# Results' rows numbered by partition, the last sums as products with the identity, and 71 blocks in place of 72

## The chip, the cores and the metric

The kernel runs on one core of a Trainium2 chip. The metric is the device time of one execution in microseconds; the median of several runs counts. One further execution was recorded by the hardware profiler; all rows come from it. The engines are PE (TensorE), DVE (VectorE), ACT (ScalarE), POOL (GpSimd) and SP (SyncE, which here issues most of the transfers).

## What is computed

One layer of a transformer over 32 sequences of 256 tokens, 128 wide: attention with 8 heads and 2 groups of keys, a layer norm, then a mixing block and a mixture of 8 experts of which each token takes two, then a last layer norm. Cut to what matters here:

```python
x = _layernorm(x + attention(x))                       # 32 x 256 x 128
# mixing and experts
n = layer_norm(x, g1, be1)
x = x + n + (n @ mix_w + mix_b)                        # kept as the residual: x12
n = layer_norm(x, g2, be2)
probs = softmax(n @ router_w)                          # 8 experts
topw, topi = top_k(probs, 2)
h = silu(n @ w1[e] + b1[e])                            # 128 -> 512
y = h @ w2[e] + b2[e]                                  # 512 -> 128
x = x + topw[0] * y[first expert] + topw[1] * y[second expert]
out = _layernorm(x)
```

## The kernel before

**Stages.** The first stage goes over the 32 sequences and does attention, both norms, the mixing and the router. For each token it leaves the residual in SBUF (`x12`, 128 partitions x 64 tiles x 128) and writes the normed row twice, once for each chosen expert, with an indirect DMA of POOL into a queue in HBM (`queue_scratch`, one region for each expert). A row has 132 floats: the 128 values, the token's number (column D, filled once at the start by a ramp in `rows_all`, L480), the first expert and the two weights. Then DVE plans the blocks: each expert's queue is cut into blocks of 256 rows. There are 16384 rows in all, so at most 64 + 7 blocks are needed; the kernel has a fixed number, `BLOCKS` = 72 (L95), and those not needed are read from spare rows that are all padding, whose token number lies outside the result, so that nothing of them is written.

**The expert stage** (L828 to L879 on PE) goes over the blocks. SP loads a block of 256 rows as two rows for each partition (`xb`, L425), four blocks in flight. PE turns it (`rows_to_columns`, L840), multiplies by w1 in three fp32r products for each quarter (L852 to L854), ACT applies silu (L980), PE multiplies by w2 in fp32 (L864), DVE adds b2 and scales by the weight (L1292, L1298), and POOL writes 2 x 128 rows with two indirect DMAs (L573) to `y_scratch`, where each token has one row for its first and one for its second expert. The row's place is `dest`, worked out by DVE from the token number in the block's row. PE runs its steps in the order up products of block i, transposes of block i+2, down products of block i-1.

**The last stage** goes over 16 pairs of sequences (512 tokens, `RT` = 4 tiles of 128). For each pair:

- SP (L432 to L443), in the step i: load both rows sets of y of the pair i+1 into `yv` (two DMAs of 256 KB, L437) when the buffer is free, then wait for ACT's end of pair i-1 and store its `o_sb` (L441). There are two buffers of `yv`.
- DVE (L1304 to L1322): `acc1` = yv[0] + x12 (L1310), `acc` = acc1 + yv[1] (L1314, which waits until ACT has read `acc` two pairs ago), four bn_stats (L1317), four bn_aggr (L1320).
- POOL (L586 to L592): variance + eps, power -0.5, mean times that, sign.
- ACT (L999): four times `o_sb` = acc x scale + bias.

PE has no part in it. SP begins the stage after all of POOL's scatters have landed (L429). `in_fours` (L69) writes every loop: some steps written out, a hardware loop of four steps a turn, and the last four steps and the tail written out.

A token's row in `y_scratch` is its number, 128 * tile + partition. A partition of a pair therefore has four rows that lie 128 rows apart, and `yv` is loaded in pieces of one row, 512 B. A partition of a block has the queue rows p and 128 + p, in pieces of 528 B.

Of the kernel before, what the change touches and what calls it, by code (L numbers as in the profile page):

```python
# [10 lines left out]
ALU = mybir.AluOpType  # L11
ACT = mybir.ActivationFunctionType
AX = mybir.AxisListType

P = 128
# [7 lines left out]
EXPERTS = 8  # L23
# [32 lines left out]
def wait(eng, sem, value):  # L56

    if not isinstance(value, int) or value > 0:
        eng.wait_ge(sem, value)


def wait_apart(eng, sem, value, apart):

    if not isinstance(value, int) or value > 0:
        eng.wait_ge(sem, value)
        eng.sem_inc(apart)


def in_fours(eng, count, step, before=1, after=1, first=1):  # L69

    for i in range(-before, 4 * first):
        step(Item(0, i, count))
    if first < count // 4 - 1:
        with eng.Fori(first, count // 4 - 1) as j:
            for off in range(4):
                step(Item(j, off, count))
    for i in range(count - 4, count + after):
        step(Item(0, i, count))


def build(nc, x, wq, wk_down, wv_down, wk_up, wv_up, wo, g1, be1, mix_w, mix_b, g2, be2, router_w, w1, b1, w2, b2, out):
# [10 lines left out]
    pair_t = out.rearrange("b t d -> (b t) d").rearrange("(n t p) d -> n p t d", n=NB // 2, p=P)  # L92
    TOKENS = NB * T
    REGION = TOKENS + BLOCK
    BLOCKS = 2 * TOKENS // BLOCK + EXPERTS  # L95
    SPARE = EXPERTS * REGION
    assert BLOCKS % 4 == 0
    queue_d = nc.dram_tensor("queue_scratch", [SPARE + EXPERTS * BLOCK, ROW], F32).ap()
    y_d = nc.dram_tensor("y_scratch", [2 * TOKENS, D], F32).ap()
    sums_d = nc.dram_tensor("sums_scratch", [REP, GROUPS, T], F32).ap()  # L100
    recips_d = nc.dram_tensor("recips_scratch", [REP, GROUPS, T], F32).ap()
    y_t = y_d.rearrange("(k n t p) d -> n p k t d", k=2, n=NB // 2, p=P)

    with ExitStack() as ctx:

# [3 lines left out]
        def sb(name, shape, dt=F32, part=None):  # L109
            return (part or stay).enter_context(nc.sbuf_tensor(name, shape, dt))  # L110

        def sem(name):
# [139 lines left out]
        dest = sb("dest", [P, 4, 2], U32)  # L252
        yb = sb("yb", [P, 4, 2, D])
        yv = sb("yv", [P, 2, 2, RT, D])
        acc1 = sb("acc1", [P, RT, D])
        acc = sb("acc", [P, 2, RT, D])
        st3 = sb("st3", [P, RT, 6])
        mv3 = sb("mv3", [P, 2, RT, 2])
        ve3 = sb("ve3", [P, RT])
        r3 = sb("r3", [P, 2, RT])  # L260
# [9 lines left out]
                 "plan_dve fold_pe fold_act fold_dve apart_pool apart_pe apart_dve apart_sp "  # L270
                 "xb_in0 xb_in1 xb_in2 xb_in3 t_done zt_done zt_lo_done w1_hi_moved up_done silu_done "
                 "down_done y_read y_scaled dest_done y_sent0 y_sent1 y_sent2 y_sent3 "
                 "yv_in0 yv_in1 fin_dve fin_pool fin_act o_out0 o_out1").split()
        S = {n: sem(n) for n in names}
        xq_in = [S["xq_in0"], S["xq_in1"]]
        xr_in = [S["xr_in0"], S["xr_in1"]]
# [19 lines left out]
        silu_done, down_done, y_read, dest_done = (S[n] for n in "silu_done down_done y_read dest_done".split())  # L296
        y_scaled, zt_lo_done, w1_hi_moved = S["y_scaled"], S["zt_lo_done"], S["w1_hi_moved"]
        fold_pe, fold_act, fold_dve = S["fold_pe"], S["fold_act"], S["fold_dve"]
        fin_dve, fin_pool, fin_act = (S[n] for n in "fin_dve fin_pool fin_act".split())

        A_DVE, A_POOL, B_DVE, B_POOL = 5, 6, 6, 5

        R_DVE = 30
        FIN = 2 + 2 * RT
        QUEUED = 16 * 2 * RT
        PLAN = 15
        SET_DVE = 17
# [46 lines left out]
        def _(sp):  # L354
# [63 lines left out]
            def step(i):  # L418
                c, p = i, i.slot
                if c.exists():  # L420
                    row = sp.value_load(rows_i[0:1, bass.ds(c.n(1), 1)], min_val=0, max_val=SPARE + (EXPERTS - 1) * BLOCK)

                    wait_apart(sp, t_done, c.n(1, -3), S["apart_sp"])
                    wait_apart(sp, dest_done, c.n(5, -15), S["apart_sp"])
                    sp.dma_start(xb[:, p], queue_d[bass.ds(row, BLOCK), :].rearrange("(m p) d -> p m d", p=P)  # L425
                                 ).then_inc(xb_in[p], 16)

            in_fours(sp, BLOCKS, step, before=0, after=0)
            for p in range(4):  # L429
                sp.wait_ge(y_sent[p], 32 * BLOCKS // 4)  # L430

            def step(i):  # L432
                c, p = i.shift(1), i.shift(1).parity
                if c.exists():
                    wait(sp, fin_dve, c.n(FIN, 2 - 2 * FIN))
                    for k in range(2):
                        sp.dma_start(yv[:, p, k], y_t[c.n(1)][:, k]).then_inc(yv_in[p], 16)  # L437
                c, p = i.shift(-1), i.shift(-1).parity
                if c.exists():
                    wait(sp, fin_act, c.n(RT, RT))  # L440
                    sp.dma_start(pair_t[c.n(1)], o_sb[:, p]).then_inc(o_out[p], 16)  # L441
# [7 lines left out]
        def _(pool):  # L449
# [3 lines left out]
            def ramp(t, pattern, start=0, by_row=0):  # L453
                const(pool.iota(t, pattern=pattern, base=start, channel_multiplier=by_row,
                                allow_small_or_imprecise_dtypes=True))
# [21 lines left out]
                                     base=-1, pattern=[[1, P]], channel_multiplier=-1))  # L477
            const(pool.memset(pad_rows[:, :, D:D + 1], NOWHERE))

            ramp(rows_all[:, :, D], [[P, TILES]], by_row=1)  # L480
            pool.wait_ge(const_ready, 19)
            const(pool.tensor_copy(ident_bf[:], ident[:]))
            pool.wait_ge(const_ready, 20)
# [114 lines left out]
        def _(pe):  # L598
# [279 lines left out]

            in_fours(pe, BLOCKS, step, before=2, after=1)  # L879


        @block.scalar
        def _(act):
# [109 lines left out]
            def step(i):  # L993
                c, p = i, i.parity
                if c.exists():
                    wait(act, fin_pool, c.n(4, 4))
                    wait(act, o_out[p], c.uses() - 16)
                    for t in range(RT):
                        nc.scalar.activation(o_sb[:, p, t], acc[:, p, t], ACT.Identity, bias=nb3[:, p, t:t + 1],  # L999
                                             scale=r3[:, p, t:t + 1]).then_inc(fin_act, 1)  # L1000

            in_fours(act, NB // 2, step, before=0, after=0)
# [3 lines left out]
        def _(dve):  # L1006
# [185 lines left out]
            def step(b):  # L1192
                even = b.parity == 0
                maxes(b, 1)
                subtract(b, 1)
                second_stats(b.shift(-4))
                latents(b.shift(-2))
                if even:
                    route(b.pair_shift(-3), 2, 17)
                else:  # L1200
                    route(b.pair_shift(-3), 20, R_DVE)

                maxes(b.shift(1), 0)
                subtract(b.shift(1), 0)
                second_norm(b.shift(-3), b)
                first_norm(b.shift(-2), b)
                router(b.shift(-4), b)
                first_stats(b.shift(-2))
                reciprocals(b.shift(-1))
                if even:  # L1210
                    route(b.shift(1).pair_shift(-3), 17, 20)
                else:
                    route(b.shift(1).pair_shift(-3), 0, 2)
# [90 lines left out]
            def step(i):  # L1304
                c, p = i, i.parity
                if not c.exists():
                    return
                wait(dve, yv_in[p], c.uses(32))
                wait(dve, fin_dve, c.n(FIN, -1))
                v.tensor_tensor(acc1[:], yv[:, p, 0], x12[:, bass.ds(c.n(RT), RT), :], ALU.add).then_inc(fin_dve, 1)  # L1310

                wait(dve, fin_act, c.n(RT, -RT))
                wait(dve, fin_dve, c.n(FIN, 1))
                v.tensor_tensor(acc[:, p], acc1[:], yv[:, p, 1], ALU.add).then_inc(fin_dve, 1)  # L1314
                wait(dve, fin_dve, c.n(FIN, 2))
                for t in range(RT):
                    v.bn_stats(st3[:, t], acc[:, p, t]).then_inc(fin_dve, 1)  # L1317
                wait_apart(dve, fin_dve, c.n(FIN, 2 + RT), S["apart_dve"])
                for t in range(RT):
                    v.bn_aggr(mv3[:, p, t], st3[:, t]).then_inc(fin_dve, 1)  # L1320

            in_fours(dve, NB // 2, step, before=0, after=0)  # L1322

# [23 lines left out]
```

## Time and profile before

| | us |
|---|---|
| median of 3 runs | 892.85 (892.7 to 898.46) |
| profiled execution, its own time | 894.62 |
| its span, first to last instruction | 892.9 |

| engine | busy us | share |
|---|---|---|
| PE | 706.7 | 79% |
| DVE | 610.8 | 68% |
| ACT | 543.1 | 61% |
| POOL | 496.2 | 56% |

In 40 slices of the span, each digit the busy tenths of a slice:

```profile
PE   5799699989999999999897640899999999992000
DVE  2345378787788888988876646567767677774664
PEclk9979799999999999999999555899999999996555
```

The first half is the attention stage (to about 490 us), then come the last rows of the queues, the plan and the first load of a block (to about 560), then the expert stage (PE full, to about 810), then the last stage, in which PE is idle and its granted clock (PEclk, in tenths of full speed) stands at half. In the transfers, the page has 72 loads of xb of 132 KB, 32 loads of yv of 256 KB and 144 scatters to `y_scratch`. An idle time in a row stands with what ended it, behind "<-".

### The profile page before, as it was taken

What the parts mean: (1) busy time and instruction counts of PE and PEld (TensorE: products, weight loads), DVE (VectorE), ACT (ScalarE), POOL (GpSimd) and SP (SyncE); (2) the same over time, 40 slices, a digit from 0 to 9 for tenths busy, and PEclk for the clock granted to TensorE, in tenths of its full rate; (3) what the DMA queues carried; (4) which work ended last, traced back from release to release, by engine and by line L of the source; (5) the groups of instructions that cost most, each with busy time, mean ns of one, the idle gap of its engine ahead of it and who ended that gap; (6) DMA issues with size and microseconds to landing.
All of it is one profiled execution on the core that took longest, in us unless ns stands there. A gap on an engine that the chain in (4) does not pass through costs nothing.

```text
span 892.9 us, 28912 instructions
## 1 busy us (share of the span) xinstructions
PE 706.7 (79%) x8257; PEld 627.5 (70%) x8258; DVE 610.8 (68%) x2211; ACT 543.1 (61%) x1359; POOL 496.2 (56%) x728
## 2 busy tenths in 40 slices
PE   5799699989999999999897640899999999992000
PEld 4577577777777777777775640899999999992000
DVE  2345378787788888988876646567767677774664
ACT  1456477767777777777775120676767676761433
POOL 2002253766777777777667766255555555555454
PEclk9979799999999999999999555899999999996555
DMA  4005411221212112122111103222222222222664
GB/s 124 19 26 155 110 52 35 64 68 47 66 52 70 55 55 67 49 67 67 51 56 55 39 28 95 71 76 77 71 74 81 72 77 66 78 69 77 177 187 130
DMA packets 95484, 66.00 MB, mean 74 GB/s; under 512 B 19778, under 2 KB 84905, under 8 KB 95416
## 3 DMA queue, kind: packets, MB, share of 16 engines
q1 hardware_dynamic: 86712, 48.09, 19.5%
q0 software_dynamic: 8704, 17.06, 5.8%
q8 instruction: 35, 0.57, 0.3%
q14 instruction: 33, 0.27, 0.1%
HBM read 41.18 MB, written 24.97 MB: 74 GB/s over the span
## 4 chain that ended last, share of the span: by engine, by line
PE 41%; DVE 19%; issue 14%; DMA 10%; POOL 6%; SPq 5%; ACT 3%; DVEq 1%; POOLq 0%; ACTq 0%
PE bank L864 14%; PE scores L853 4%; PE scores L852 4%; PE scores L854 4%; DMA rec_bc<-recips_scratch 4%; PE bank L671 3%; DMA recips_scratch<-recips 3%; SPq L386 2%; DVE negm L1047 2%; POOL queue_scratch L513 2%; DMA yv<-y_scratch 2%; PE bank L840 2%; ACT diff L910 2%; PE scores L646 2%; DVE st L1089 2%
## 5 line engine op out<-in xcount | busy, mean ns | idle before, releaser
L573 POOL DMA_INDIRECT y_scratch<-yb,dest x144 | 140.1, 973 | 120.5 <-DVE gate_b L1276 94.5
L980 ACT ACTIVATE hT<-scores,b_cur 128x256 f32<-128x256 f32 x288 | 113.2, 475 | 75.7 <-PE scores L854 74.6
L900 ACT ACTIVATE probsT<-bank 128x512 f32<-128x512 f32 x192 | 113.3, 607 | 55.7 <-PE bank L671 55.1
L864 PE MATMUL bank<-w_sb,hT 128*128 x1152 | 140.2, 275 | 0.0
L864 PEld LDWEIGHTS bank<-w_sb,hT 128*128 128x128 f32 x1152 | 134.2, 192 | 0.0
L671 PE MATMUL bank<-ident,diff 128*128 128x128 f32 x768 | 120.5, 288 | 0.0
L910 ACT ACTIVATE diff<-scores,negm 128x256 f32<-128x256 f32 x320 | 107.0, 434 | 19.1 <-DVE negm L1047 17.6
L1046 DVE TENSOR_REDUCE negm<-scores 128x4 f32<-128x1024 f32 x64 | 78.2, 1222 | 41.8 <-PE scores L656 41.6
L671 PEld LDWEIGHTS bank<-ident,diff 128*128 128x128 f32 x768 | 86.6, 145 | 19.4 <-issue 12.5
L529 POOL TENSOR_TENSOR cen<-a_sb,mv 128x256 f32<-128x256 f32 x32 | 19.8, 620 | 130.0 <-DVE mv L1092 120.7
L852 PE MATMUL scores<-zT_hi,w_cur 128*128 128x256 f32 x288 | 87.7, 305 | 0.0
L646 PE MATMUL scores<-k_sb,q_sb 32*128 32x256 f32 x512 | 48.5, 448 | 47.0 <-ACT diff L910 46.1
L853 PE MATMUL scores<-zT_lo,w_cur 128*128 128x256 f32 x288 | 81.8, 284 | 0.0
L854 PE MATMUL scores<-zT_hi,w_cur 128*128 128x256 f32 x288 | 81.4, 283 | 0.0
L513 POOL DMA_INDIRECT queue_scratch<-rows_all,slots x64 | 67.4, 1053 | 21.7 <-issue 21.2
L513 POOL DMA_INDIRECT queue_scratch<-stage,slots x64 | 67.8, 1059 | 20.6 <-issue 20.6
L686 PE MATMUL bank<-probsT,v_sb 128*32 128x256 f32 (+1 forms) x1024 | 67.5, 336 | 0.8 <-DVE logits L1081 0.8
L1282 DVE CAST w_cur<-w_sb 128x512 fp32r x72 | 32.7, 454 | 51.4 <-issue 26.0
L690 PE MATMUL bank<-probsT,ones_col 128*32 128x256 f32 (+1 forms) x1024 | 65.3, 327 | 0.0
L646 PEld LDWEIGHTS scores<-k_sb,q_sb 32*128 32x128 f32 x512 | 22.2, 191 | 60.1 <-issue 60.1
L999 ACT ACTIVATE o_sb<-acc,nb,r 128x128 f32<-128x128 f32 x64 | 26.3, 482 | 56.4 <-POOL nb L592 56.4
L926 ACT COPY ys<-bank 128x512 f32<-128x512 f32 x64 | 38.4, 601 | 30.0 <-PE bank L690 30.0
(197 smaller groups left out, 1775.3 us busy)
## 6 DMA issues: line engine op xcount, KB each, us to landing
xb<-queue_scratch SPq DMA_DIRECT2D x72, 132.0 KB, 2.2
rec_bc<-recips_scratch SPq DMA_DIRECT2D x128, 64.0 KB
yv<-y_scratch SPq DMA_DIRECT2D x32, 256.0 KB, 3.2
xq<-in_L_attn_x SPq DMA_DIRECT2D x32, 128.0 KB
xr<-in_L_attn_x SPq DMA_DIRECT2D x32, 128.0 KB
out<-o_sb SPq DMA_DIRECT2D x16, 256.0 KB, 2.2
y_scratch<-yb,dest POOLq DMA_INDIRECT x144
queue_scratch<-pad_rows SPq DMA_DIRECT2D x16, 132.0 KB, 2.6
```

Of the source, the lines that this page charges most:

```text
L513: pool.indirect_dma_start(out=queue_d, out_offset=bass.IndirectOffsetOnAxis(ap=slots[:, q.parity, k, t:t + 1], axis=0), in_=row, in_offset ...
L573: pool.indirect_dma_start(out=y_d, out_offset=bass.IndirectOffsetOnAxis(ap=dest[:, p, m:m + 1], axis=0), in_=yb[:, p, m, :], in_offset=Non ...
L646: mm(X[:, r, 0:T], q_sb[lat, p, g, P:T], k_sb[lat, p, g, :], start=True, stop=False, skip_group_check=True)
L671: ins = tr(o[:, r * P:(r + 1) * P], diff[:, g, r, at:at + P], ident[:])
L852: mm(o, hi, zT_hi[:, p], start=True, stop=False)
L853: mm(o, hi, zT_lo[:, p], start=False, stop=False)
L854: ins = mm(o, lo, zT_hi[:, p], start=False, stop=True)
L864: ins = mm(bank[4 + p][:, m * P:(m + 1) * P], hT[:, p, f, m * P:(m + 1) * P], w2_sb[:, bass.ds(e, 1), f, :].rearrange("p e d -> p (e d)"), ...
L900: nc.scalar.activation(probsT[:, g, f].rearrange("p r k -> p (r k)"), ring(f"f{f}", g, c)[:], ACT.Exp).then_inc(exp_done, 1)
L910: ins = nc.scalar.activation(diff[:, g, r, at:at + n], X[:, r, at:at + n], ACT.Identity, bias=negm[:, g, t, r:r + 1])
L980: nc.scalar.activation(hT[:, p, f, :], bank[2 * p + f // 2][:, (f % 2) * BLOCK:(f % 2 + 1) * BLOCK], ACT.Silu, bias=b1_cur[:, p, f:f + 1]) ...
L1046: v.tensor_reduce(negm[:, g, 1], X[:, :, 0:T], axis=AX.X, op=ALU.max, negate=True)
```

## The change

Three edits.

- **Row numbers.** The ramp in `rows_all` gives the token in partition p of tile t of pair n the number 512 n + 4 p + t. `y_t` reads with that order, so that the four rows of a partition lie together: 2 KB pieces for `yv`, 128 of them in a DMA in place of 512. The loads of `xb` give a partition the queue rows 2p and 2p + 1, in one piece of 1056 B. `out` is written as before.
- **Last sums.** `acc` lies in two PSUM banks. PE makes it for each pair from three fp32 products with the identity, 512 columns each: x12, yv[0], yv[1]. The first waits for ACT and for bn_stats of two pairs ago, the second for both loads. DVE's two additions and `acc1` go; bn_stats and ACT read the bank. SP's loads wait for PE (`fin_pe`) where they waited for DVE's second addition. `st3` has two buffers.
- **71 blocks**, with `in_fours` changed so that the count need not be a multiple of four: the loop has the same 16 turns, and three steps are written out behind it in place of four.

```diff
-    BLOCKS = 2 * TOKENS // BLOCK + EXPERTS
+    BLOCKS = 2 * TOKENS // BLOCK + EXPERTS - 1
-    y_t = y_d.rearrange("(k n t p) d -> n p k t d", k=2, n=NB // 2, p=P)
+    y_t = y_d.rearrange("(k n p t) d -> n p k t d", k=2, n=NB // 2, p=P)
-        acc1 = sb("acc1", [P, RT, D])
-        acc = sb("acc", [P, 2, RT, D])
+        acc = bank[0:2]
-        FIN = 2 + 2 * RT
+        FIN = 2 * RT
-                    sp.dma_start(xb[:, p], queue_d[bass.ds(row, BLOCK), :].rearrange("(m p) d -> p m d", p=P)
+                    sp.dma_start(xb[:, p], queue_d[bass.ds(row, BLOCK), :].rearrange("(p m) d -> p m d", p=P)
-                    wait(sp, fin_dve, c.n(FIN, 2 - 2 * FIN))
+                    wait(sp, fin_pe, c.n(1, -1))
-            ramp(rows_all[:, :, D], [[P, TILES]], by_row=1)
+            ramp(rows_all[:, :, D].rearrange("p (n t) -> p n t", t=2 * QT), [[2 * T, NB // 2], [1, 2 * QT]], by_row=2 * QT)
+            pe.wait_ge(y_read, BLOCKS)
+            pe.wait_ge(silu_done, FT * BLOCKS)
+
+            def step(i):
+                c, p = i, i.parity
+                if not c.exists():
+                    return
+                wait(pe, fin_act, c.n(RT, -RT))
+                wait(pe, fin_dve, c.n(FIN, RT - 2 * FIN))
+                mm(acc[p][:], ident[:], x12[:, bass.ds(c.n(RT), RT), :].rearrange("p t d -> p (t d)"),
+                   start=True, stop=False)
+                wait(pe, yv_in[p], c.uses(32))
+                for k in range(2):
+                    ins = mm(acc[p][:], ident[:], yv[:, p, k].rearrange("p t d -> p (t d)"), start=False, stop=k == 1)
+                ins.then_inc(fin_pe, 1)
+
+            in_fours(pe, NB // 2, step, before=0, after=0)
-                        nc.scalar.activation(o_sb[:, p, t], acc[:, p, t], ACT.Identity, bias=nb3[:, p, t:t + 1],
+                        nc.scalar.activation(o_sb[:, p, t], acc[p][:, t * D:(t + 1) * D], ACT.Identity, bias=nb3[:, p, t:t + 1],
-                wait(dve, yv_in[p], c.uses(32))
-                wait(dve, fin_dve, c.n(FIN, -1))
-                v.tensor_tensor(acc1[:], yv[:, p, 0], x12[:, bass.ds(c.n(RT), RT), :], ALU.add).then_inc(fin_dve, 1)
-
-                wait(dve, fin_act, c.n(RT, -RT))
-                wait(dve, fin_dve, c.n(FIN, 1))
-                v.tensor_tensor(acc[:, p], acc1[:], yv[:, p, 1], ALU.add).then_inc(fin_dve, 1)
-                wait(dve, fin_dve, c.n(FIN, 2))
+                wait(dve, fin_pe, c.n(1, 1))
+                wait(dve, fin_dve, c.n(FIN, -FIN))
                 for t in range(RT):
-                    v.bn_stats(st3[:, t], acc[:, p, t]).then_inc(fin_dve, 1)
+                    v.bn_stats(st3[:, p, t], acc[p][:, t * D:(t + 1) * D]).then_inc(fin_dve, 1)
```

## Rows read from the trace of the kernel before

**Rows 1.** Busy time by stretch: length, engines' busy us, granted clock, DMA share, GB/s.
```profile
core 0: us, PE busy (x) PEld busy (x) DVE busy (x) ACT busy (x) POOL busy (x), PEclk, DMA share, GB/s
...
590.00:818.00 228.00, 220.10 (x1930) 219.91 (x1928) 156.68 (x704) 148.96 (x380) 129.20 (x133) 0.99 0.25 70
...
830.00:893.00 63.00, 0.00 (x0) 0.00 (x0) 35.03 (x136) 24.60 (x60) 28.75 (x56) 0.50 0.59 173
```

**Rows 2.** Chain of waits in the expert stage: start us, us, what.
```profile
591.32 1.79 PE bank L864 x16
594.74 1.79 PE bank L864 x16
```

**Rows 3.** Chain of waits in the last stage, the same columns.
```profile
817.21 0.38 SPq L437
817.65 3.26 DMA yv<-y_scratch
...
858.20 0.70 DVE acc L1310
...
866.10 0.40 SPq L441
866.75 0.37 SPq L437
...
870.68 0.70 DVE acc L1310
```

**Rows 4.** Timeline, last stage: start us, us, engine, line, what, idle before.
```profile
861.27 0.69 DVE L1310 TENSOR_TENSOR acc<-yv,x 128x512 f32<-128x512 f32 x1 [0.23 <-DVE mv L1320]
861.33 0.72 POOL L586 TENSOR_SCALAR ve<-mv 128x4 f32<-128x4 f32 x1 [3.30 <-DVE mv L1320]
...
884.59 0.87 DVE L1317 BATCH_NORM_STATS2 st<-acc 128x6 f32<-128x128 f32 x4
...
886.28 0.23 POOL L586 TENSOR_SCALAR ve<-mv 128x4 f32<-128x4 f32 x1 [2.42 <-DVE mv L1320]
...
888.57 1.65 ACT L999 ACTIVATE o_sb<-acc,nb,r 128x128 f32<-128x128 f32 x4 [3.04 <-POOL nb L592]
```

**Rows 5.** Timeline: ACT from PSUM, PE at full clock, PE at half clock.
```profile
207.37 1.99 ACT L910 ACTIVATE diff<-scores,negm 128x256 f32<-128x256 f32 x6
...
239.52 1.03 PE L712 MATMUL bank<-xT,wk_rep 128*128 128x256 f32 x4
...
563.16 0.41 PE L853 MATMUL scores<-zT_lo,w_cur 128*128 128x256 f32 x1
...
563.38 0.41 PE L854 MATMUL scores<-zT_hi,w_cur 128*128 128x256 f32 x1
```

**Rows 6.** ACT's instructions by line and shape, both from PSUM: busy us, mean ns.
```profile
L910 ACT ACTIVATE diff<-scores,negm 128x256 f32<-128x256 f32 x160 | 77.5, 485 | 19.1 <-DVE negm L1047 17.6
L910 ACT ACTIVATE diff<-scores,negm 128x128 f32<-128x128 f32 x160 | 61.2, 382 | 0.0
```

**Rows 7.** DVE's instructions by line and shape, source in PSUM and in SBUF.
```profile
L1056 DVE TENSOR_TENSOR diff<-scores,negm 128x512 f32<-128x512 f32 x32 | 22.1, 692 | 2.6
...
L1310 DVE TENSOR_TENSOR acc<-yv,x 128x512 f32<-128x512 f32 x16 | 11.2, 698 | 26.2 <-DMA yv<-y_scratch 25.7 <-DVE mv L1320 0.2
```

**Rows 8.** Busy time by stretch of 1 us, while w1 and then w2 are loaded.
```profile
84.00:85.00 1.00, 1.00 (x12) 1.00 (x10) 0.00 (x0) 1.00 (x3) 0.00 (x0) 1.00 1.06 408
...
90.00:91.00 1.00, 1.00 (x11) 0.73 (x13) 0.00 (x0) 0.72 (x2) 0.97 (x1) 1.00 1.06 291
```

**Rows 9.** Busy time by stretch of 3.4 us, around changes of the granted clock.
```profile
443.40:446.80 3.40, 1.58 (x38) 1.42 (x37) 3.18 (x16) 2.85 (x9) 2.26 (x4) 1.00 0.15 49
...
470.60:474.00 3.40, 1.32 (x16) 1.16 (x19) 3.21 (x14) 2.55 (x8) 2.31 (x3) 1.00 0.12 40
474.00:477.40 3.40, 3.40 (x52) 2.52 (x47) 3.30 (x8) 1.56 (x4) 2.69 (x5) 0.56 0.17 54
...
565.80:569.20 3.40, 3.40 (x29) 3.40 (x29) 2.09 (x11) 2.84 (x7) 0.00 (x0) 0.89 0.16 40
```

More of the change, by code:

```diff
@@ L72, in in_fours @@
         step(Item(0, i, count))
-    if first < count // 4 - 1:
-        with eng.Fori(first, count // 4 - 1) as j:
+    last = (count - 1) // 4
+    if first < last:
+        with eng.Fori(first, last) as j:
             for off in range(4):
                 step(Item(j, off, count))
-    for i in range(count - 4, count + after):
+    for i in range(4 * last, count + after):
         step(Item(0, i, count))
@@ L94, in build @@
     REGION = TOKENS + BLOCK
-    BLOCKS = 2 * TOKENS // BLOCK + EXPERTS
+    BLOCKS = 2 * TOKENS // BLOCK + EXPERTS - 1
     SPARE = EXPERTS * REGION
-    assert BLOCKS % 4 == 0
     queue_d = nc.dram_tensor("queue_scratch", [SPARE + EXPERTS * BLOCK, ROW], F32).ap()
@@ L254, in build @@
         yv = sb("yv", [P, 2, 2, RT, D])
-        acc1 = sb("acc1", [P, RT, D])
-        acc = sb("acc", [P, 2, RT, D])
-        st3 = sb("st3", [P, RT, 6])
+        acc = bank[0:2]
+        st3 = sb("st3", [P, 2, RT, 6])
         mv3 = sb("mv3", [P, 2, RT, 2])
@@ L272, in build @@
                  "down_done y_read y_scaled dest_done y_sent0 y_sent1 y_sent2 y_sent3 "
-                 "yv_in0 yv_in1 fin_dve fin_pool fin_act o_out0 o_out1").split()
+                 "yv_in0 yv_in1 fin_pe fin_dve fin_pool fin_act o_out0 o_out1").split()
         S = {n: sem(n) for n in names}
@@ L298, in build @@
         fold_pe, fold_act, fold_dve = S["fold_pe"], S["fold_act"], S["fold_dve"]
-        fin_dve, fin_pool, fin_act = (S[n] for n in "fin_dve fin_pool fin_act".split())
+        fin_pe, fin_dve, fin_pool, fin_act = (S[n] for n in "fin_pe fin_dve fin_pool fin_act".split())
         A_DVE, A_POOL, B_DVE, B_POOL = 5, 6, 6, 5
         R_DVE = 30
-        FIN = 2 + 2 * RT
+        FIN = 2 * RT
         QUEUED = 16 * 2 * RT
@@ L429, in _ @@
             for p in range(4):
-                sp.wait_ge(y_sent[p], 32 * BLOCKS // 4)
+                sp.wait_ge(y_sent[p], 32 * ((BLOCKS + 3 - p) // 4))
             def step(i):
@@ L1307, in step @@
                     return
-                wait(dve, yv_in[p], c.uses(32))
-                wait(dve, fin_dve, c.n(FIN, -1))
-                v.tensor_tensor(acc1[:], yv[:, p, 0], x12[:, bass.ds(c.n(RT), RT), :], ALU.add).then_inc(fin_dve, 1)
-                wait(dve, fin_act, c.n(RT, -RT))
-                wait(dve, fin_dve, c.n(FIN, 1))
-                v.tensor_tensor(acc[:, p], acc1[:], yv[:, p, 1], ALU.add).then_inc(fin_dve, 1)
-                wait(dve, fin_dve, c.n(FIN, 2))
+                wait(dve, fin_pe, c.n(1, 1))
+                wait(dve, fin_dve, c.n(FIN, -FIN))
                 for t in range(RT):
-                    v.bn_stats(st3[:, t], acc[:, p, t]).then_inc(fin_dve, 1)
-                wait_apart(dve, fin_dve, c.n(FIN, 2 + RT), S["apart_dve"])
+                    v.bn_stats(st3[:, p, t], acc[p][:, t * D:(t + 1) * D]).then_inc(fin_dve, 1)
+                wait_apart(dve, fin_dve, c.n(FIN, RT), S["apart_dve"])
                 for t in range(RT):
-                    v.bn_aggr(mv3[:, p, t], st3[:, t]).then_inc(fin_dve, 1)
+                    v.bn_aggr(mv3[:, p, t], st3[:, p, t]).then_inc(fin_dve, 1)
             in_fours(dve, NB // 2, step, before=0, after=0)
```

## The prediction

> **What bounds the kernel now.** I read the busy time by stretch first, to see which engine fills which stage. From 590 to 818 us PE is busy for 220 of 228 us at full granted clock; from 830 us to the end it does nothing, its clock stands at half, DVE, ACT and POOL are each busy for 39 to 56% of the time and the DMA share is 0.59 [rows 1]. So the expert stage is set by PE and the last stage by a chain that goes round through several engines. The chain of waits gives the pace of the first: the same group of down products starts at 591.32 and at 594.74, one block in 3.42 us [rows 2]. For the last stage I read the chain as well. It waits for a load of yv and passes DVE's first addition at 858.20 and again at 870.68 [rows 3]: 12.48 us. The ring is SP's: the load of pair c+2 is issued behind the store of pair c-1, so that three pairs pass in a turn, 4.16 us each. From the store (866.10, right after ACT) to the load is 0.65, from there to the data in DVE 3.93 (870.68 less 866.75) [rows 3]. An undisturbed pass from the first bn_stats (884.59) through POOL to the end of ACT (888.57 + 1.65 = 890.22) is 5.63 us [rows 4]. With the two additions of 0.69 [rows 7] and their hops, and the time for which POOL stood still beside DVE, that makes the 12.48: POOL's ve takes 0.72 us at 861.33, beside an addition of DVE, and 0.23 at 886.28, alone [rows 4]. The stage lasts from the issue of the first load (817.21 [rows 3]) to the end of the last store's issue (890.22 + 0.4): 73.4 us.
>
> **One block fewer.** The 72nd block is always padding. Its up, transpose and down products and everything around them go; the loop stays as long and the written-out tail has three blocks in place of four. PE sets the pace, so the saving is one turn, **3.42 us** [rows 2]. What lies behind PE's last product (addition, scaling, four scatters of POOL, the last landing) moves with it. Bounds: 3.42, and 1.9 if POOL held that tail: it is busy for 129.2 us in the 228 [rows 1], 57% of a turn. I take 3.4, since PE alone is full up to the tail.
>
> **xb in 1056 B pieces.** The loads are issued several blocks ahead, PE is full while they run [rows 1], so only the first, for which PE stands still, can show. 0.1 us at most; I take nothing. If the loads were not covered, 71 of them at 0.1 would be 7 us, but PE has no wait for them in the stretch.
>
> **yv in 2 KB pieces.** The same 512 KB a pair in a quarter of the pieces. In the trace, a load with 2 KB pieces (w1) moves 408 GB/s from 84 to 85 us, and one with 512 B pieces (w2) 291 GB/s from 90 to 91, both at a DMA share of 1.06 [rows 8]. 512 KB take 1.3 us at the one and 1.8 at the other; with part of it under the issue, I take 0.3 us off each landing: 3.6 in place of 3.93, and 3.4 for the first, which took 3.7 (817.21 to 817.65 + 3.26) [rows 3]. Bounds: nothing, and 0.7.
>
> The Trainium skill (DMA: Bandwidth & Descriptors, Specifications) puts the size for line rate at 512 B and up, which speaks against a gain here. The 291 against 408 GB/s do not agree with it. By the rule the first landing stays at 3.7 and the sum is 0.3 us higher.
>
> **The sums on PE.** Three fp32 products of 512 columns per pair. The trace has 256 columns: four records (two products of two records each) in 1.03 us, the last of them with its drain, about 0.38, so 0.216 from one to the next [rows 5]. That is 0.43 for a product of 256 columns, 0.87 for 512, **2.6 us a pair** at full clock. At half clock one pass of 256 columns starts 0.22 us behind the one before it (563.16, 563.38), where each record above has two passes in 0.216 [rows 5]: twice the time, **5.2 us a pair**. DVE loses its two additions, 1.38 us, and keeps bn_stats and bn_aggr, which now read PSUM. Here is the point of the change: PE was idle, but its products lie on the chain, not beside it. The product with x12 needs no load, but it waits until ACT has read the same bank two pairs ago (`fin_act`). Behind that wait in PE's queue stand both products of yv, and behind these DVE, POOL and ACT. Before, DVE could add yv and x12 ahead of that wait. So there is a new **ring of two pairs**: hop 0.1, three products 2.6, hop 0.15, then from bn_stats to ACT's end. The hops are estimates, from the 0.23 us that DVE stood idle for a release [rows 4], less the part that is the engine's own; each is between 0 and 0.3.
>
> That last term: 5.63 [rows 4], less what ACT gains from PSUM, plus what DVE loses. ACT: four instructions of 128 columns from SBUF take 1.65 [rows 4], with steps of about 0.39 between starts. From PSUM, six instructions, of 256 and 128 columns in turn, take 1.99 [rows 5]; less the last one's 0.38 that is five steps in 1.61, and one of 256 columns is 0.1 longer than one of 128 [rows 6], so the step of 128 columns is about 0.26. These have a bias and no scale from SBUF; o_sb has both. Bounds 0.26 and 0.39; I take 0.32, the middle, which is 0.25 us less per pair. DVE: 512 columns take 698 ns from SBUF and 692 with PSUM as a source [rows 7]; I take 0.1 us a pair for safety, bounds 0 and twice that. So 5.5 us.
>
> The Trainium skill (VectorE: DVE Perf Modes, The TRN2 errata) has DVE's fixed cost from PSUM at 120 cycles and from SBUF at 58, which is 65 ns for each bn_stats, and speaks against this edit; the two rows just read show no difference. By it the last term would be 0.16 us longer and, over seven rounds, the sum 1.1 us.
>
> Ring of two at full clock: 0.1 + 2.6 + 0.15 + 5.5 = 8.35, **4.17 us a pair**. Ring of three (load): 0.66 + 3.6 + 1.75 (two products) + 0.15 + 5.5 = 11.66, 3.89 a pair, shorter, so the faster loads bring almost nothing. At half clock: 0.1 + 5.2 + 0.15 + 5.5 = 10.95, 5.5 a pair. All are against 4.16 now.
>
> **Which clock.** The stage starts at half: PE has waited since the last block [rows 1]. At half clock PE would be busy for 5.2 of 5.5 us, and in such stretches the trace shows it rise (565.80 to 569.20: 0.89, on the way to full [rows 9]). At full clock PE is busy for 62% of the time, but two pairs come close together and then leave a gap of 2 us or more. The stretch from 443.4 with 1.58 of 3.4 us busy kept full clock; the one from 470.6 with 1.32 of 3.4 busy was followed by 0.56 [rows 9]. What happens here is open either way. I take a changing clock, with one third of the products at half: 0.87 us more in a round.
>
> Sum of the last stage: first pair 3.4 + 3.45 (two products at half) + 0.15 + 5.5 = 12.5; the second ends 3.5 later (between 2.6 and 5.2, three products); seven more rounds of 8.35 + 0.87 = 64.5; store 0.4. Together 80.9, against 73.4: **+7.5**. With the block, **+4.1 us**. The profiled execution had 894.62 us outside and a span of 892.9; it would come to 898.7. The median of the three runs, 892.85, lies 1.8 below that execution; with the same step it becomes **897**.
>
> **Rivals.**
> - *Full clock throughout* from the second pair: 12.5 + 3.5 + 58.5 + 0.4 = 74.9, +1.5, with the block -1.9: **891**, and 889 with ACT at 0.26. For it: the row at 443.4. Against it: the ones at 470.6 and 474 [rows 9].
> - *The clock stays at half*: 12.5 + 5.2 + 76.7 + 0.4 = 94.8, +21.4, with the block +18: **911**, slower. For it: the stage has half clock now, and at 474 PE was busy for 3.40 of 3.40 us at 0.56 [rows 9]. Against it: the rise at 566 behind a PE as busy. It decides from the point where dense products of 5.2 us in 5.5 do not lift the clock.
> - *The loads set the pace and gain more than 0.3*, with the ring of two held off by quick reads of PSUM: both low bounds, landing 3.2 and ACT 0.26, give (0.66 + 3.2 + 1.75 + 0.15 + 5.25) / 3 = 3.67 a pair by the loads and 4.05 by the banks, so 71 to 72 us and **887**; below 884 only if the expert stage gains too.
> - *The pieces don't become larger in effect*: the loads land as before; ring of three 12.0, 4.0 a pair, still under the ring of two: **897**.
>
> **How the numbers follow.** A changing clock, with the pieces as they may be: 0.48. Full clock: 0.25. Half clock: 0.10. The loads or more, down to 884 and below: 0.12. ACT and DVE at their dear bounds with a changing clock, 902 to 904: 0.05. The likeliest gives 897. The range leaves out the half clock and the lowest end of the quick case: 886 to 905. About 1%, 8.9 us, is what a measurement of this kernel can tell from no change: faster than 883.9 only in a part of the quick case, 0.09; slower than 901.8 with half clock, dear reads and a part of the changing clock, 0.20; within it 0.71.
>
> **What would show it.** In the profile after: 71 xb loads and 142 scatters; an expert stage shorter by 3.4 us; yv landing about 0.3 us sooner; PE busy for 42 us or more in the last stage, with a clock between 0.6 and 0.9; ACT waiting two pairs back to release the first product; POOL's ve at 0.23 throughout. I am wrong if ACT's step is not 0.32, if the clock does not move as said, or if DVE waits for loads as often as now.

## The result and the profile after

The kernel after takes 902.12 us (median of 13 runs, 898.58 to 908.85) against 892.72 us (13 runs) of the kernel before: ratio 1.0107, with a 95% interval of 1.0082 to 1.0132. The forecast was 897, with a range of 886 to 905. The profiled execution takes 904.41 us with a span of 902.6, 9.8 us more than that of before.

The slices of the page:

```profile
PE   5799589999989999999886722999999999965674
DVE  2354567877888888898785554776767677742222
PEclk9999899999999999999998555999999999997888
```

PE's last four slices, the last stage, are busy between 40 and 79% of the time, DVE's are down to 20-odd per cent, and the granted clock of PE there is between 0.7 and 0.9: neither half nor full. The chain of waits, from the end of the expert stage on (start us, us, what), answers to [rows 2] and [rows 3]:

```profile
592.37 1.79 PE bank L863 x16
595.80 1.79 PE bank L863 x16
...
800.75 3.58 PE bank L863 x32
...
812.03 0.34 SPq L436
812.43 2.91 DMA yv<-y_scratch
815.38 3.69 PE scores L893 x4
...
823.02 1.51 ACT o_sb L1016 x4
824.58 1.13 PE scores L889 x2
825.71 3.37 PE scores L893 x4
829.10 0.90 DVE st L1328 x4
...
833.45 1.15 ACT o_sb L1016 x3
...
834.84 1.12 PE scores L889 x2
835.96 3.38 PE scores L893 x4
```

The turn of the last stage no longer goes through a load. After the first one (812.43) it is PE, DVE, POOL, ACT and back to PE at L889, the product with x12 that waits for ACT of two pairs ago: 824.58, 834.84, and so on to 886.93, 10.4 us for two pairs, 5.2 a pair against 4.16 before [rows 3]. The waits of the stretch from 805 us on say the same (engine, line, for whom, us in total, times, longest):

```profile
DVE st L1328 <- PE scores L893: 67.4, 16, 13.7
...
PE scores L889 <- ACT o_sb L1016: 22.6, 7, 3.5
...
PE scores L893 <- DMA yv<-y_scratch: 9.3, 1, 9.3
```

DVE waits for PE in each of the 16 pairs; PE waits for ACT, once for every two pairs and up to 3.5 us, and for a load just once, the first. Where the 9.8 us come from, stretch by stretch of the two profiled executions:

| stretch | before | after |
|---|---|---|
| start to the first block's transposes on PE | 559.9 | 558.7 |
| from there to PE's last down product | 250.2 | 245.6 |
| from there to the issue of the first load of yv | 7.1 | 7.7 |
| last stage, first load's issue to last store's issue | 73.4 | 88.2 |

The expert stage is 4.6 us shorter: one turn, 3.43, and 1.2 because PE's clock rose sooner at its start. Over the twelve kernels of this document, each with one profile, that rise came 4.1 to 7.3 us behind the first transposes (4.1 here, 6.7 before), and the first transposes came at 552.6 to 559.9 us. So neither this 1.2 us nor the 1.2 of the first stretch can be put down to the change. The last stage is 14.8 us longer.

The products of one turn, and the granted clock beside them (columns as in [rows 4] and [rows 1]):

```profile
825.54 3.52 PE L893 MATMUL scores<-yv,ident 128*128 128x512 f32 x4
...
829.81 1.88 PE L893 MATMUL scores<-yv,ident 128*128 128x512 f32 x4
```

```profile
822.00:825.00 3.00, 0.42 (x1) 0.30 (x2) 0.94 (x7) 1.50 (x4) 1.98 (x6) 1.00 0.00 0
825.00:829.00 4.00, 4.00 (x7) 1.59 (x6) 0.00 (x0) 1.50 (x4) 0.35 (x2) 0.58 0.83 247
829.00:833.00 4.00, 2.69 (x7) 0.91 (x5) 2.39 (x15) 0.00 (x0) 1.64 (x4) 0.99 0.47 146
```

The clock is still full when the first pair's product with x12 starts (824.58), falls while its two products with yv run, and is full again for the second pair. In later turns it falls a little sooner (from 886.93 on, x12 takes 1.96 us and the two of yv 2.58), and the first pair's three products take the same 4.5 us.

### The profile page after: what moved, and what is told of

Same layout as the page of the kernel before. It is cut to its first block, busy times and chain, and to the rows that moved or that the text cites. A ratio compares the mean times of both kernels' runs of the same rounds, so it can differ in the third digit from the quotient of the medians.

```text
span 902.6 us, 28955 instructions
## 1 busy us (share of the span) xinstructions
PE 757.1 (84%) x8323; PEld 643.7 (71%) x8324; DVE 586.3 (65%) x2168; ACT 537.3 (60%) x1353; POOL 487.3 (54%) x726
## 4 chain that ended last, share of the span: by engine, by line
PE 48%; DVE 15%; issue 13%; DMA 7%; POOL 7%; SPq 4%; ACT 4%; DVEq 1%; POOLq 0%; ACTq 0%
PE bank L863 14%; PE bank L670 4%; PE scores L852 4%; PE scores L851 4%; PE scores L853 4%; DMA rec_bc<-recips_scratch 3%; PE scores L893 3%; DMA recips_scratch<-recips 2%; POOL queue_scratch L512 2%; ACT diff L927 2%; SPq L385 2%; DVE negm L1064 2%; PE scores L645 2%; PE bank L685 2%; PE bank L839 2%
## 5 line engine op out<-in xcount | busy, mean ns | idle before, releaser
L572 POOL DMA_INDIRECT y_scratch<-yb,dest x142 | 137.9, 971 | 118.6 <-DVE gate_b L1293 93.6
L997 ACT ACTIVATE hT<-scores,b_cur 128x256 f32<-128x256 f32 x284 | 111.2, 474 | 73.9 <-PE scores L853 73.9
L863 PE MATMUL bank<-w_sb,hT 128*128 x1136 | 138.3, 275 | 0.0
L863 PEld LDWEIGHTS bank<-w_sb,hT 128*128 128x128 f32 x1136 | 132.3, 192 | 0.0
L851 PE MATMUL scores<-zT_hi,w_cur 128*128 128x256 f32 x284 | 86.0, 303 | 0.0
L853 PE MATMUL scores<-zT_hi,w_cur 128*128 128x256 f32 x284 | 79.8, 281 | 0.0
L1016 ACT ACTIVATE o_sb<-scores,nb,r 128x128 f32<-128x128 f32 x64 | 24.0, 456 | 74.2 <-POOL nb L591 74.2
L1328 DVE BATCH_NORM_STATS2 st<-scores 128x6 f32<-128x128 f32 x64 | 14.3, 285 | 67.4 <-PE scores L893 67.4
```

Source lines behind the costliest of these rows:

```text
L572: pool.indirect_dma_start(out=y_d, out_offset=bass.IndirectOffsetOnAxis(ap=dest[:, p, m:m + 1], axis=0), in_=yb[:, p, m, :], in_offset=Non ...
L851: mm(o, hi, zT_hi[:, p], start=True, stop=False)
L853: ins = mm(o, lo, zT_hi[:, p], start=False, stop=True)
L863: ins = mm(bank[4 + p][:, m * P:(m + 1) * P], hT[:, p, f, m * P:(m + 1) * P], w2_sb[:, bass.ds(e, 1), f, :].rearrange("p e d -> p (e d)"), ...
L997: nc.scalar.activation(hT[:, p, f, :], bank[2 * p + f // 2][:, (f % 2) * BLOCK:(f % 2 + 1) * BLOCK], ACT.Silu, bias=b1_cur[:, p, f:f + 1]) ...
```

## The experiments

Each ratio is to the kernel before, run in the same batch. Its median was 892.61 us in the batch of the first four experiments and 893.59 in the next batch, of four more; two (fillers only at the start, and the last one) ran in a third batch, with 895.31. Across batches the ratios compare better than the times. "Last stage" is, as above, from the issue of the first load of yv to the end of the last store's issue in the profile.

### The two other edits alone

The sums back on DVE, with the new row numbers and 71 blocks (against the kernel after):

```diff
-        acc = bank[0:2]
+        acc1 = sb("acc1", [P, RT, D])
+        acc = sb("acc", [P, 2, RT, D])
...
-                wait(dve, fin_pe, c.n(1, 1))
...
+                v.tensor_tensor(acc1[:], yv[:, p, 0], x12[:, bass.ds(c.n(RT), RT), :], ALU.add).then_inc(fin_dve, 1)
...
+                v.tensor_tensor(acc[:, p], acc1[:], yv[:, p, 1], ALU.add).then_inc(fin_dve, 1)
```

> The kernel after without the sums on PE: new row numbers and 71 blocks, DVE adds as before. Theory (the loss is all in the products, on a ring of two pairs): expert stage 3.4 us shorter, about 0.6 of it given back in POOL's scatters behind it; yv lands 0.4 us sooner and its issue is 0.2 shorter, and since the last stage of before is set by the ring of three pairs through the load (12.48 us), a turn falls to about 11.9, the stage from 73.4 to about 70.5: 887 us, ratio 0.994. Rival (the row numbers or the pieces cost something, in the scatters or the loads): 893 or more. Rival (the pieces bring nothing, 512 B were as good): 890.

Measured: 887.65 us, ratio 0.994 (0.9914 to 0.9967), last stage 70.7. The two edits that remain are worth having together, and the third costs 14.5 us on top of them (902.1 against 887.65). The chain of its last stage is the ring of three of the kernel before, a little tighter:

```profile
831.05 0.34 SPq L437
831.58 2.70 DMA yv<-y_scratch
...
834.51 0.70 DVE acc L1310
...
846.57 0.34 SPq L437
847.09 2.95 DMA yv<-y_scratch
```

From the second issue's start to the data is 3.5 us (834.5 less 831.05), where it was 3.93 [rows 3]; ACT's ends come 11.9 us apart for three pairs (826.1, 837.7, 850.1, 862.1, 873.8) where they came 12.5 apart.

The kernel before with only the block count changed:

```diff
-    BLOCKS = 2 * TOKENS // BLOCK + EXPERTS
+    BLOCKS = 2 * TOKENS // BLOCK + EXPERTS - 1
```

> The kernel before with 71 blocks alone. Theory: one turn of PE, 3.4 us, less 0.6 that the scatters behind the last block give back: 890 us, ratio 0.997. Rival (POOL's scatters set the tail, so a block is worth what POOL spends on it, 2.55 us for two scatters, or less): 890.5 to 892. Rival (the new split of the loop costs as much as it saves): 892.7.

Measured: 889.71 us, ratio 0.9965 (0.9938 to 0.9993). The block is worth 3 us; its interval, 0.6 to 5.5 us, holds the theory and the first rival alike. The profile tells a little more: the tail from PE's last product to the first load is 7.8 us where it was 7.1, so a part of the turn is given back there, as POOL's scatters run back to back behind the last block: the last one starts 5.5 us behind PE's last product (810.66 less 805.12), where it was 4.9 (815.04 less 810.10).

The kernel after with the old row numbers:

```diff
-    y_t = y_d.rearrange("(k n p t) d -> n p k t d", k=2, n=NB // 2, p=P)
+    y_t = y_d.rearrange("(k n t p) d -> n p k t d", k=2, n=NB // 2, p=P)
...
-            ramp(rows_all[:, :, D].rearrange("p (n t) -> p n t", t=2 * QT), [[2 * T, NB // 2], [1, 2 * QT]], by_row=2 * QT)
+            ramp(rows_all[:, :, D], [[P, TILES]], by_row=1)
```

> The kernel after with the old row numbers: yv in 512 B pieces, xb in 528 B pieces, sums on PE, 71 blocks. Theory: in the kernel after the ring of two pairs through the banks sets the pace and PE never waits for a load past the first, so the pieces are worth only the first landing and less: 902 to 904 us, last stage 88 to 90 us, a turn of two pairs still 10.5. Rival (the larger pieces do carry part of the kernel after): 905 to 908, with PE waiting for loads in each turn.

Measured: 903.08 us, ratio 1.0115 (1.0081 to 1.0149), last stage 86.6. With the sums on PE, the row numbers make no difference that can be measured; the last stage is even 1.6 us shorter in this profile than in that of the kernel after, and below the 88 expected. Between the runs with the sums on DVE they bring about 2 us (889.71 to 887.65), with intervals that overlap, and a last stage of 70.7 in place of 75.0 in one profile of each. That a faster load is worth something only where a load is on the ring fits this, but the gain there is not shown clear of noise.

### Is it the two banks?

Four banks for the sums, so that the product with x12 waits for ACT of four pairs ago:

```diff
-        acc = bank[0:2]
+        acc = bank[0:4]
...
-                wait(pe, fin_act, c.n(RT, -RT))
-                wait(pe, fin_dve, c.n(FIN, RT - 2 * FIN))
+                wait(pe, fin_act, c.n(RT, -3 * RT))
+                wait(pe, fin_dve, c.n(FIN, RT - 4 * FIN))
...
+                wait_apart(dve, fin_pool, c.n(4, -4), S["apart_dve"])
```

> The kernel after with the sums in four PSUM banks in place of two (and bn_aggr behind POOL's end of two pairs ago, which the bank's wait implied before). Theory: the product with x12 no longer waits for ACT of two pairs ago; the ring of three pairs through the load is next: 0.66 + 3.3 + 1.75 (3.5 at half clock) + 0.15 + 5.5 = 11.4 to 13.1 us for three pairs, 3.8 to 4.4 a pair against 5.3 in the kernel after: last stage 68 to 74 us, 883 to 889 us. Rival (PE's own time at the changing clock sets the pace, banks or not): a pair stays near 5 us and the whole at 897 or more.

Measured: 891.76 us, ratio 0.9999 (0.9969 to 1.003), last stage 74.8. Ten us of the loss go with the wait; the time is 3 us above the theory's band and 5 below the rival's. The waits from 812 us on show the ring of three back in place:

```profile
PE scores L893 <- DMA yv<-y_scratch: 24.2, 9, 9.2
...
PEld scores L889 <- ACT o_sb L1016: 0.7, 3, 0.2
```

PE waits for loads nine times; on ACT only its weight loads (PEld) wait, three times and 0.7 us in all. A turn of three pairs takes 12.0 to 13.1 us (ACT's ends at 823.7, 836.1, 848.2, 861.4, 873.4 and 885.4), within the 11.4 to 13.1 expected; the stage had been added up too low, as 12.6 for the first pair, five such turns and the store make 70 to 79. The clock still fell three times in the stage.

### Is it the clock?

PE kept at work in its gaps by bf16 products into an unused bank, 40 while it waits for the first load and 8 behind each odd pair:

```diff
+                if isinstance(i.group, int) and i.off == 0:
+                    for n in range(40):
+                        mm(bank[7][:], ident_bf[:], mask_bf[:].rearrange("p r k -> p (r k)"), start=True, stop=True)
                 wait(pe, yv_in[p], c.uses(32))
...
                 ins.then_inc(fin_pe, 1)
+                if p == 1:
+                    for n in range(8):
+                        mm(bank[7][:], ident_bf[:], mask_bf[:].rearrange("p r k -> p (r k)"), start=True, stop=True)
```

> The kernel after with idle PE kept at work: 40 bf16 products into an unused bank while PE waits for the first load, and 8 behind the products of each odd pair, about 1.7 us at full clock, in the 3.4 us gap of each turn. All its sums are the same. Theory (ring of two pairs, made longer by products at half clock): the granted clock stays full, a turn of two pairs falls from 10.5 to 0.24 + 2.6 + 5.5 = 8.35, the last stage from 88.3 to about 72: 886 us. Rival (the clock is a mere sign, and the turn is set by something else): a turn stays above 10 and the whole at 900 or more. Rival (the fillers delay the chain themselves): a turn of 8.35 to 10.5, 890 to 900.

Measured: 891.95 us, ratio 0.9982 (0.9954 to 1.001), last stage 76.3. The stretch from 818 to 870 us, first in the kernel after and then here (length, busy us of PE, its weight loads, DVE, ACT and POOL, granted clock, DMA share, GB/s):

```profile
818.00:870.00 52.00, 35.61 (x61) 13.93 (x60) 12.71 (x80) 15.03 (x40) 17.01 (x40) 0.83 0.47 146
```

```profile
818.00:870.00 52.00, 43.31 (x112) 16.31 (x113) 14.33 (x92) 18.04 (x48) 20.25 (x48) 1.00 0.56 176
```

The clock goes from 0.83 to 1.00, and useless work on PE makes the kernel after 10 us faster; 1.7 of them lie in the first pair, which now ends 10.7 us behind the first load's issue and not 12.5. The turn, from its chain of waits:

```profile
837.37 1.12 PE scores L889 x2
838.49 1.73 PE scores L896 x4
840.34 0.14 DVE st L1334
...
844.82 1.15 ACT o_sb L1022 x3
...
846.21 1.12 PE scores L889 x2
```

This one takes 8.84 us (the six from 819.85 to 872.25 take 8.7 on average), of which 2.97 are the three products up to DVE's start, 5.64 go from there to ACT's end at 845.98, and 0.24 from there back to PE. I had expected 8.35; the rival with fillers in the way fits the number as well, but PE waits for ACT here too before its next x12 product (8.4 us in the stage), so they stand in nobody's way. The turn is the ring of two itself. Even at full clock it is 4.4 us a pair, and 4.16 was the pace before.

The same fillers, but only ahead of the first pair and once between the first and the second:

```diff
...
                 ins.then_inc(fin_pe, 1)
+                if isinstance(i.group, int) and i.off == 0:
+                    for n in range(8):
+                        mm(bank[7][:], ident_bf[:], mask_bf[:].rearrange("p r k -> p (r k)"), start=True, stop=True)
```

> The kernel after with 40 bf16 fillers while PE waits for the first load, and 8 more once, between the products of the first and the second pair; none later. They only set the second pair 1.7 us further behind the first, so that the two chains of pairs lie half a turn apart and PE's idle time comes in two pieces of about 1.5 us a turn in place of one of 3. Theory (the clock falls in each turn because the two pairs come close together and leave one long gap): it stays full with no fillers in the turns, a turn takes 8.9 us as with fillers, last stage 76 to 79: 890 to 893 us. Rival (PE is busy too little at full clock, however it is spread; only more work keeps the clock): it falls again in each turn, 10.5 us, last stage 86 or more: 899 us and up. Rival (the pairs drift together again, as the load of each is issued behind ACT's end of an earlier one): a few turns at full clock, then as after, 893 to 899.

Measured: 896.27 us, ratio 1.0018 (0.9986 to 1.0049), last stage 81.6. PE's timeline, with its idle time in brackets:

```profile
836.16 1.12 PE L889 MATMUL scores<-x,ident 128*128 x2 [1.45 <-DVE mv L1337]
...
840.74 1.12 PE L889 MATMUL scores<-x,ident 128*128 x2 [1.75 <-ACT o_sb L1022]
...
844.78 1.12 PE L889 MATMUL scores<-x,ident 128*128 x2 [1.20 <-DVE st L1334]
...
849.59 1.26 PE L889 MATMUL scores<-x,ident 128*128 x2 [1.97 <-ACT o_sb L1022]
850.64 3.48 PE L896 MATMUL scores<-yv,ident 128*128 128x512 f32 x4
```

As long as the pairs lie evenly, with gaps of 1.2 to 1.75 us, the clock is full and the products of yv take 1.88 us. The pairs drift, a gap of 1.97 us comes, and the same products take 3.48. From there on the gaps are 3.0 to 3.5 us and the clock falls in every turn:

```profile
818.00:850.00 32.00, 21.46 (x50) 8.26 (x49) 9.92 (x64) 10.55 (x28) 12.23 (x30) 1.00 0.52 164
850.00:884.00 34.00, 24.28 (x41) 9.59 (x40) 7.63 (x48) 10.55 (x28) 11.57 (x27) 0.81 0.51 160
```

This was the third of the expectations. It fits a loss that keeps itself up: with slow products the second pair comes out close behind the first, that leaves one long gap, and behind it the clock falls in the next first pair. Why the pairs drifted is not shown.

### Is it the time of the products at all?

Three bf16 products of constants in place of the three fp32 ones, behind the same waits. This kernel leaves the sum out:

```diff
-                mm(acc[p][:], ident[:], x12[:, bass.ds(c.n(RT), RT), :].rearrange("p t d -> p (t d)"),
-                   start=True, stop=False)
+                mm(acc[p][:].rearrange("p (t d) -> p t d", t=RT), ident_bf[:], earlier[:].unsqueeze(1).broadcast_to([P, RT, P]), start=True, stop=False)
...
```

> The kernel after with its three fp32 products per pair replaced by three bf16 products of constants of the same 512 columns, behind the same waits: the sum isn't computed, its time on PE is a quarter. Theory: ring of two 0.24 + 0.65 (1.3 at half clock) + 5.5 = 6.4 to 7.0, ring of three through the load 0.7 + 3.5 + 0.4 to 0.9 + 0.15 + 5.6 = 10.4 to 10.9; 3.5 to 3.6 a pair, last stage about 63 us: 876 to 879 us. Rival (the loss lies in what reads the PSUM banks, or in the order of SP's queue, and not in the time of the products): 888 or more.

Measured: 882.22 us, ratio 0.9866 (0.9823 to 0.9909), last stage 64.9, at half clock throughout. A turn of two pairs takes about 7.3 us (ACT's ends at 845.0, 852.3, 859.7, 866.8). The rival of PSUM reads or SP's order falls. The numbers lie 3 to 6 us above the theory's band: the ring of two, 7.3 and not 6.4 to 7.0, is the longer one here as well.

### Versions that beat both

The sums on DVE, four buffers of yv and the loads issued one pair earlier (against the run with the sums on DVE):

```diff
-        yv = sb("yv", [P, 2, 2, RT, D])
+        yv = sb("yv", [P, 4, 2, RT, D])
...
-                c, p = i.shift(1), i.shift(1).parity
+                c, p = i.shift(2), i.shift(2).slot
                 if c.exists():
-                    wait(sp, fin_dve, c.n(FIN, 2 - 2 * FIN))
+                    wait(sp, fin_dve, c.n(FIN, 2 - 4 * FIN))
```

> New row numbers and 71 blocks, DVE adds as before, and yv has four buffers, so that SP issues the load of pair i+2 where it issued that of pair i+1. Theory (the last stage of before, and of the run with the sums on DVE, is set by the ring of three pairs through the load): that ring becomes one of four pairs with the load out of the way; next are DVE's own time, about 3.1 us a pair, and the ring of two through acc, 6.8 us: 3.4 a pair, last stage 58 to 62 us against 70.7: 876 to 879 us. Rival (the transfers themselves are the limit, 768 KB a pair): about 4 us a pair and 886.

Measured: 882.93 us, ratio 0.9869 (0.9832 to 0.9907), last stage 64.9. DVE waits for a load once, the first. The time is 4 us above the 876 to 879 expected. The ring of two through acc is left, at 7.3 us (ACT's ends at 832.7, 840.0, 847.2, 854.5, 861.8), longer than the 6.8 expected. POOL's instructions are stretched beside DVE's additions:

```profile
L588 POOL TENSOR_TENSOR r<-ve,half_neg 128x4 f32<-128x4 f32 x16 | 19.8, 1237 | 3.2 <-POOL ve L586 3.2
L586 POOL TENSOR_SCALAR ve<-mv 128x4 f32<-128x4 f32 x16 | 7.6, 472 | 17.9 <-DVE mv L1320 12.1 <-ACT o_sb L999 5.2
```

Its four take 2.3 us a pair (1237 + 472 + 320 + 284 ns), in the kernel after 1.7 (1037 + 227 + 198 + 238). That is enough for the 0.5, though no run takes it away alone.

The sums on PE with four banks, four buffers of yv and the loads one pair earlier:

```diff
-        yv = sb("yv", [P, 2, 2, RT, D])
-        acc = bank[0:2]
+        yv = sb("yv", [P, 4, 2, RT, D])
+        acc = bank[0:4]
...
-                c, p = i.shift(1), i.shift(1).parity
-                if c.exists():
-                    wait(sp, fin_pe, c.n(1, -1))
+                c, p = i.shift(2), i.shift(2).slot
+                if c.exists():
+                    wait(sp, fin_pe, c.n(1, -3))
...
```

> The kernel after with four PSUM banks, four buffers of yv and the loads issued two pairs ahead. Theory: neither the banks nor the loads close a ring under 4 us a pair; what is left is PE's own time, 2.6 us at full clock and 5.2 at half, and POOL's 2.3. If the clock stays up: 3 us a pair, 876 to 879 us for the whole. If it moves as in the kernel after (a third of the time at half): 3.4 to 3.9 a pair, 880 to 886. Rival (half clock throughout): 5.2 a pair and 903 or more.

Measured: 876.18 us, ratio 0.9796 (0.9759 to 0.9833), last stage 58.4. With neither ring closed the pairs follow at about 3 us, PE has no gap above 1.1 us behind the first pair, and the clock stays up without fillers: 0.96 from 818 to 870 us, the rest being the end of the first pair's slow products (0.60 from 818 to 820) and the idle PE behind the last pair.

```profile
818.00:870.00 52.00, 42.68 (x92) 16.25 (x90) 20.32 (x128) 24.12 (x64) 27.28 (x64) 0.96 0.65 208
```

The same with the 40 fillers ahead of the first pair (against that run):

```diff
+                if isinstance(i.group, int) and i.off == 0:
+                    for n in range(40):
+                        mm(bank[7][:], ident_bf[:], mask_bf[:].rearrange("p r k -> p (r k)"), start=True, stop=True)
                 wait(pe, yv_in[p], c.uses(32))
```

> The run with four banks and four buffers of yv, and 40 bf16 fillers while PE waits for the first load. Theory: there the first two pairs had their products at half clock, 12.4 us from the first load's issue to ACT's first end against 10.8 in the run with fillers, and the clock then stayed up; so only these 1.7 us, and perhaps a further one of the second pair, go: last stage 56 to 57, 874 us against 876. Rival (the later pairs are bound by the transfers and take it back): 876.

Measured: 873.02 us, ratio 0.9774 (0.9733 to 0.9815), last stage 56.9, the lowest median of all. Against the run without fillers the 3 us lie within both intervals; the last stage is 1.5 us shorter in the profile.

## Why the prediction was right, and where it was not

**The ring.** The step that mattered held: products on the chain, not beside it, and a new ring of two pairs through ACT's read of the bank. The profile shows it in place in every turn, four banks take it away, and cheap products shorten it.

**The step that failed: what a turn costs.** The time lies in the range, 5 us above the point. Predicted was a turn of 9.2 us, 8.35 and 0.87 for a third of the products at half clock; measured are 10.4, and both terms were too small.

- *The clock.* The share of slow products was right: of the six in a turn about two run at half, as 4.5 us (824.58 to 829.10) in place of 2.97 is 1.5 more, at 0.87 a product. But they aren't spread over the pairs. Both belong to the first pair of a turn, and the second pair stands behind it in PE's queue, so the turn pays the 1.5 us whole, where I had charged each pair a third. The run with fillers measures the term: 10.4 less 8.84 is 1.6 us a turn.
- *The ring at full clock*, 8.35 predicted, 8.84 measured. Products up to DVE's start take 2.97 against 2.75, the way back from ACT to PE 0.24 against 0.1. From bn_stats to ACT's end it is 5.5 in the kernel after (829.10 to 834.60), as predicted, and 5.64 with fillers. Small hops, each taken too low, are 0.4 to 0.5 us a turn.

**The sum** of the last stage was 80.9 and is 88.2. Its first term was 12.5 and came out so (812.03 to ACT's end at 824.52). The second pair ended 2.6 behind in place of 3.5, as the clock rose in between. The seven turns carry the difference: 72.8 (ACT's ends at 827.08 and 899.88) in place of 64.5. The last stage alone is 7.3 us off. That the point is off by only 5 is in part luck: in the profiled execution both stretches ahead were 1.2 us shorter than the change explains.

**ACT and DVE from PSUM.** ACT's four instructions take 1.50 us in place of 1.65 [rows 4], a step of 0.35 where I took 0.32. bn_stats has 285 ns by the page of the profile, 280 before: 5 ns. By the figures of the Trainium skill (VectorE: DVE Perf Modes, The TRN2 errata) it would be an estimated 65 ns more for each; the trace does not agree.

```profile
L1016 ACT ACTIVATE o_sb<-scores,nb,r 128x128 f32<-128x128 f32 x64 | 24.0, 456 | 74.2 <-POOL nb L591 74.2
...
L1328 DVE BATCH_NORM_STATS2 st<-scores 128x6 f32<-128x128 f32 x64 | 14.3, 285 | 67.4 <-PE scores L893 67.4
```

**POOL beside DVE.** With DVE's additions gone, POOL's r takes 1037 ns in each pair, and took 1195 on average before. The prediction had this gain in it, as its 5.63 was a pass with no addition beside POOL. The Trainium skill (SBUF — State Buffer, Who interferes with whom) says that a DVE instruction with two inputs in SBUF contends with a POOL instruction that reads SBUF; the trace agrees, with 1237 ns in the run where DVE adds most closely.

**Loads.** The median from issue to landing went from 3.2 to 2.8 us: 0.4 where I took 0.3. The size was right, but its ground was not. I had read 408 and 291 GB/s as pieces of 2 KB and of 512 B [rows 8]; the transfers of both stretches average 2 KB (0.41 MB in 199 packets, 0.29 MB in 142), so their rates say nothing of the size of the pieces. The last stage does. From 825 to 885 us the kernel after and the run with the old row numbers move the same 9.44 MB, the one in 9792 packets, the other in 19008:

```profile
q1 hardware_dynamic: 9792, 9.44, 49.9%
```

```profile
q1 hardware_dynamic: 19008, 9.44, 54.9%
```

The 5% of 60 us are 3 us for 12 pairs, 0.25 a pair. That the loads would bring nearly nothing beside the ring of two is shown by the same two kernels (902.1 against 903.1 us); that they bring something where the load is on the ring is only suggested by the two runs with the sums on DVE.

**The block** was worth 3.4 in the expert stage, as said, and 0.6 of it came back in the tail. I had named POOL's scatters as the bound and not taken them.

**The chances.** Within 1% had 0.71 and slower by over 1% 0.20; the median, 902.12, lies just beyond 901.8 and so in the case that had 0.20, though the ratio's interval, 1.0082 to 1.0132, lies across the line. The mechanism that came about is the likeliest, a changing clock, at its dear end. I had let that case reach beyond 901.8 only with dear reads; a clock surcharge spread wrongly, with hops taken too low, was enough.

## What to carry to other kernels

Work moved to an idle engine is free only if it is beside the chain: ask what it waits for, what stands behind it in that engine's queue, and how many buffers close the ring; here two more banks and two more load buffers turned a loss of 1.1% into a gain of 2.0%. And an engine that is only busy in bursts may not run them at full clock: here the burst behind a gap of 2.9 to 3.5 us cost 4.5 us in place of 2.97. Charge the slow products to the pair that meets them, whole, and not as an average.

## What the runs showed of the hardware that I had not expected

The fall of the clock locked itself to the turn of the kernel: in the kernel after PE's gap is 2.9 to 3.5 us in each turn and its next products are slow, in all of the seven turns behind the first. With one nudge at the start, the gaps stayed between 1.2 and 1.75 us and the clock full for some 28 us, until one gap of 1.97 us; the locked state then came back and stayed.

The length of the last gap alone doesn't decide, though. In the run with four banks, where three pairs make a turn, the clock fell behind three of the five longest waits for a load after the first (3.24, 2.04 and 2.63 us) and not behind the other two (2.73 and 2.47):

```profile
840.32 1.98 PE L893 MATMUL scores<-yv,ident 128*128 128x512 f32 x4 [2.73 <-DMA yv<-y_scratch]
...
852.49 3.21 PE L893 MATMUL scores<-yv,ident 128*128 128x512 f32 x4 [2.04 <-DMA yv<-y_scratch]
```

Behind 2.73 us of idle time the products ran at full clock, behind 2.04 slow. What else goes into it stays open here.
